# First token group computed with the weight rows outermost, and quantized tokens transposed on TensorE

## What was changed

The phases of the first group are summed with the rows of the weights outermost: a row's 24 matmuls go to all eight chunks before the next row. All eight sums stand in PSUM at once, two in a bank, each pair cleared first by a matmul with zeros. The folds, the gates of the prefix and the first group's phases come one after another, and ScalarE and VectorE take their work in that order; the gates of the second group move from the loop to between phase 1 and phase 2. The rows of W_out follow those of W_D in the stream without the first w1 blocks among them, so the ternary work begins eight slots later. The quantized tiles are transposed by eight matmuls with an identity into PSUM, cast by ScalarE and stored to HBM transposed, twelve and thirteen slots after the tile began; stage C reads them with three plain loads a group. The diff, cut to its core:

```diff
     return None
-T2_SLOT = 24 + 2 * NU
-FIN_SLOT = 16 + 2 * NU
+LOOP_SLOT = 24
+T1_SLOT = LOOP_SLOT
+FIN_SLOT = T1_SLOT + 2 * NU
+T2_SLOT = FIN_SLOT + 8
 def build_stream():
...
     s += [("bt", 0, c) for c in range(8)] + [("it", 0, c) for c in range(8)]
     s += [("xq", i, h) for i in range(NPRE) for h in range(2)]
     s += [("w", 1, c) for c in range(8)]
-    for slot in range(8, 24 * NAG):
+    s += [("xo", 1, 0), ("xo", 1, 1)]
+    s += [("w", 2, c) for c in range(8)]
+    for slot in range(LOOP_SLOT, 24 * NAG):
         g, r = divmod(slot, 24)
         if r in (10, 12) and g + 1 < NAG:
             s.append(("xo", g + 1, (r - 10) // 2))
-        if slot < 16:
-            s.append(("w", 2, slot - 8))
         if tern_at(slot):
             s.append(tern_at(slot))
     return s
...
 NSLOT = 24 * NAG
-LADDER_STEPS = 30
+LADDER_STEPS = 32
+def tile_place(t):
+    g, si = tile_group(t)
+    return 24 * (g + 1) + 9 * si
 def build_nc():
     nc = bass.Bass("TRN2", target_bir_lowering=False)
...
     def wait_slot(eng, n):
-        if n < 4:
+        if n < LOOP_SLOT + 4:
+            eng.wait_ge(z_ev, 2 * (n - LOOP_SLOT) + 2)
             return
         g, r = divmod(n - 4, 24)
         ph, m = divmod(r, 8)
         eng.wait_ge((xp_ev, y_ev, z_ev)[ph], g * 8 + m + 1)
+    def attn_out(slot, w):
+        if slot < LOOP_SLOT:
+            return ps_a[:, (slot % 8) * AW:(slot % 8) * AW + w]
+        return ps_a[:, (slot % 4) * 512:(slot % 4) * 512 + w]
+    def wait_chunk(eng, slot):
+        eng.wait_ge(attn_mm, (slot | 1) + 1 if slot < LOOP_SLOT else slot + 1)
     def wait_stream_done(eng):
         for item in STREAM[-RS:]:
...
                 sp_tern_store(sp, STREAM[n - lag][1], STREAM[n - lag][2])
     def sp_group_r1q(sp, g):
-        a0 = g * GW
         if g >= 2:
             sp.wait_ge(m1_mm, NP * (g - 1))
-        sp.wait_ge(r1q_st, 16 * (2 * g + 4))
-        for c in range(8):
-            sp.dma_start(out=r1qg[g % 2][:, c * RQW:(c + 1) * RQW],
-                         in_=r1q_hbm[a0:a0 + RQW, c * 128:(c + 1) * 128],
-                         transpose=True).then_inc(r1t_ld[g % 2], 16)
+        sp.wait_ge(r1q_st, 16 * (2 * g + 3))
+        d = r1qg[g % 2][:].rearrange("p (c t) -> p c t", c=8)
+        for j in range(3):
+            t = 2 * g + j
+            sp.dma_start(out=d[:, :, j * 128:(j + 1) * 128],
+                         in_=r1q_hbm[t * 128:(t + 1) * 128, :].rearrange(
+                             "p (c t) -> p c t", c=8)).then_inc(r1t_ld[g % 2], 16)
     def sp_stage_c(sp):
         for i in range(4):
...
             mm = pe.matmul(o, sh, ml, start=False, stop=(c == 7))
         mm.then_inc(gate_mm, 1)
+    def qt_psum(t):
+        return ps_tr[:] if t < NT - 1 else ps_t[:, 0:8 * tile_rows(t)]
+    def pe_qt(pe, t):
+        e = tile_rows(t)
+        pe.wait_ge(lad_a, LA * (t + 1))
+        if t == NT - 1:
+            pe.wait_ge(dq_cp, 3)
+        elif tile_place(t + 1) <= tile_place(t) + QT_PLACE:
+            pe.wait_ge(lad_v, LV * (t + 1) + 4)
+        if t == 0:
+            pe.wait_ge(idb_a, 1)
+        for c in range(8):
+            mm = pe.matmul(qt_psum(t)[:, c * e:(c + 1) * e], q_b[0:e, c * 128:(c + 1) * 128],
+                           s_idb[0:e, 0:e], start=True, stop=True)
+        mm.then_inc(qt_mm, 1)
     def pe_transposes(pe, t):
         g, si = tile_group(t)
         uw = tile_rows(t)
         pe.wait_ge(z_ev, 8 * (g + 1))
         if t >= 1:
             pe.wait_ge(lad_v, LV * (t - 1) + 4)
+        n = sum(tile_place(k) + QT_PLACE <= tile_place(t) for k in range(t))
+        if n:
+            pe.wait_ge(qt_ev, n)
         for m in range(8):
             c0 = m * AWM + si * 128
             tr = pe.transpose(ps_tr[0:uw, m * 128:(m + 1) * 128],
                               zS[g % 2][:, c0:c0 + uw], s_idf[:])
         tr.then_inc(tr_pe, 1)
+    def pe_first_phase(pe, ph):
+        src_h, src_l = (pB_h, pB_l) if ph == 1 else (X_hi[0], X_lo[0])
+        for k in range(8):
+            wait_used(pe, "w", ph, k)
+            if ph == 0 and k % 4 == 0:
+                pe.wait_ge(x_hi, x_index("xo", 0, k // 4) + 1)
+                wait_used(pe, "xo", 0, k // 4)
+            elif ph > 0:
+                pe.wait_ge((xp_lo, y_lo)[ph - 1], k + 1)
+            mh = src_h[:, k * AWM:k * AWM + AW]
+            ml = src_l[:, k * AWM:k * AWM + AW]
+            for m in range(8):
+                od = attn_out(m, AW)
+                wc = k * H + m * 128
+                if k == 0 and m % 2 == 0:
+                    if ph > 0:
+                        pe.wait_ge((xp_ev, y_ev)[ph - 1], m + 2)
+                    pe.matmul(ps_a[:, m * AW:(m + 2) * AW], q_b[:, 0:128], q_b[:, 0:2 * AW],
+                              start=True, stop=False)
+                pe.matmul(od, W_hi[ph][:, wc:wc + 128], mh, start=False, stop=False)
+                pe.matmul(od, W_hi[ph][:, wc:wc + 128], ml, start=False, stop=False)
+                mm = pe.matmul(od, W_lo[ph][:, wc:wc + 128], mh, start=False,
+                               stop=(k == 7 and m % 2 == 1 and ph != 1))
+                if k == 7 and ph == 1:
+                    if m == 0:
+                        pe.wait_ge(hs_lo, 1)
+                        pe.wait_ge(ca_hi, 4)
+                    mm = pe.matmul(od, CA[:, m * 128:(m + 1) * 128], hsA[0][:, 0:AW],
+                                   start=False, stop=(m % 2 == 1))
+                if k == 7:
+                    mm.then_inc(attn_mm, 1)
     def pe_chunk(pe, slot):
         g, r = divmod(slot, 24)
         ph, m = divmod(r, 8)
         g0, w = agroup(g)
-        od = ps_a[:, (slot % 4) * 512:(slot % 4) * 512 + w]
+        od = attn_out(slot, w)
         wait_slot(pe, slot)
         src_h, src_l = (pB_h, pB_l) if ph == 1 else (X_hi[g % 2], X_lo[g % 2])
         for k in range(8):
             wc = k * H + m * 128
             if m == 0:
-                if g == 0:
-                    wait_used(pe, "w", ph, k)
                 if ph == 0 and k % 4 == 0:
                     pe.wait_ge(x_hi, x_index("xo", g, k // 4) + 1)
                     wait_used(pe, "xo", g, k // 4)
...
         mm.then_inc(attn_mm, 1)
     def pe_stage_b(pe):
-        pe_chunk(pe, 0)
+        pe.wait_ge(pad_v, 1)
+        pe_first_phase(pe, 0)
         pe.wait_ge(c_early, 16 * NEARLY)
         for c in range(8):
             pe_fold_b(pe, c)
-            if c in (1, 3, 5):
-                pe_chunk(pe, (c + 1) // 2)
         pe.nop().then_inc(gt_mm, 1)
-        pe_chunk(pe, 4)
         pe.wait_ge(c_mid, 16 * NMID)
         pe_fold_rest(pe)
         pe_gates(pe, "xo", 0)
         for i in range(NPRE):
             pe_gates(pe, "xq", i)
-        for slot in range(8, NSLOT):
+        pe_first_phase(pe, 1)
+        pe_gates(pe, "xo", 1)
+        pe_first_phase(pe, 2)
+        for slot in range(LOOP_SLOT, NSLOT):
             pe_chunk(pe, slot)
             if tile_piece(slot, 0) is not None:
                 pe_transposes(pe, tile_piece(slot, 0))
+            if tile_piece(slot, QT_PLACE) is not None:
+                pe_qt(pe, tile_piece(slot, QT_PLACE))
             g, r = divmod(slot, 24)
             if r == 20 and g + 1 < NAG:
                 pe_gates(pe, "xo", g + 1)
...
         for i in range(NP * (NG + 2)):
             L, p = divmod(i, NP)
             q, g2 = L - 1, L - 2
-            if tile_piece(NSLOT + i, 0) is not None:
+            if i < LADDER_STEPS and tile_piece(NSLOT + i, 0) is not None:
                 pe_transposes(pe, tile_piece(NSLOT + i, 0))
+            if i < LADDER_STEPS and tile_piece(NSLOT + i, QT_PLACE) is not None:
+                pe_qt(pe, tile_piece(NSLOT + i, QT_PLACE))
             if i == 2 * NP:
                 pe.wait_ge(lad_v, LV * NT)
+                pe.wait_ge(qt_ev, NT - 1)
             if g2 >= 0:
                 for j in range(8 * p, 8 * p + 8):
                     pe_m2(pe, g2, j)
...
                       ).then_inc(g_fill, 1)
         v.tensor_copy(Gv[:, :, 64:80], wfgt[:].rearrange("p (c t) -> p c t", c=8)
                       ).then_inc(g_fill, 1)
-        for slot in range(5):
+        for slot in range(8):
             dve_slot(v, slot)
         v.wait_ge(gt_tr, 1)
         v.tensor_copy(Gv[:, :, 0:16], ps_g[0][:, 0:8 * S].rearrange("p (c t) -> p c t", c=8)
                       ).then_inc(g_fill, 1)
-        dve_slot(v, 5)
         v.wait_ge(bias_mm, 1)
         v.tensor_add(bG[:], ps_g[1][0:GM, 0:1], bgate[:]).then_inc(bias_v, 1)
         v.wait_ge(bias_v, 1)
         v.tensor_add(bG[0:S, :], bG[0:S, :], ps_g[1][0:S, 1:2]).then_inc(bias_v, 1)
-        for slot in (6, 7):
-            dve_slot(v, slot)
         v.wait_ge(wg_hi, 1)
         v.wait_ge(bias_v, 2)
         v.tensor_sub(WG_lo[:].rearrange("p (c t) -> p c t", c=2),
...
                     v.memset(gs[1][64:80, AWM:AWM + 2], 0.0).then_inc(setup_v, 1)
                     v.wait_ge(setup_v, 6)
                 dve_scan(v, "xq", i - 1)
+        for c in range(2):
```

(101 more changed lines are left out.)

## What the kernel has to compute

```python
xp = x @ W_in + b_in
Bx = (xp @ W_B + b_B) @ B_mat
ig = sigmoid(xp @ W_ig + b_ig); fg = sigmoid(xp @ W_fg + b_fg)
h_t = fg_t * h_(t-1) + ig_t * Bx_t              # a scan along the tokens
y = tanh(hs @ C_mat + (xp @ W_D + b_D))
y = layernorm(y @ W_out + b_out + xp) * gamma + beta
x = layernorm(x + y)
act_quant(v) = clip(round(v * s), -128, 127) / s,  s = 127 / max|v| of the token
ternary(w) = clip(round(w / mean|w|), -1, 1) * mean|w|
xq = act_quant(x)
h = silu(depthwise_conv1d(xq @ ternary(w1).T))
x = layernorm(x + act_quant(h) @ ternary(w2).T)
```

## Where the time went without the edit

| what | before |
|---|---|
| time, median of 3 | 1246.77 us (1243.85 to 1335.87) |
| the profiled execution's own time | 1242.63 us |
| its span, slowest core | 1241.1 us |
| busy, TensorE matmul | 1105.5 us (89%) |
| busy, VectorE / ScalarE | 814.1 us (66%) / 777.2 us (63%) |
| chain that ended last | PE 53%, DVE 14%, ACT 12%, issue 12%, DMA 6% |
| granted TensorE clock, span of 40 slices | 1.0 for most, 0.66 mean from 120 to 150 us |
| DMA from 0 to 30 us, and from 90 to 120 us | 243 GB/s, and 258 GB/s |

### Its profile

The page is one execution under the profiler, slowest core; times in us unless marked ns, Lnnn a source line. Parts: engine busy times, 40 slices in busy tenths (PEclk is TensorE's granted clock), DMA queues, the critical chain, the costliest instruction groups (busy, mean ns, idle before and its releaser), DMA issues.

```text
span 1241.1 us, 25999 instructions; the slowest of 8 cores (1234.9 to 1241.1 us)
## 1 busy us (share of the span) xinstructions
PE 1105.5 (89%) x8474; PEld 843.0 (68%) x8474; DVE 814.1 (66%) x1502; ACT 777.2 (63%) x1230; POOL 227.4 (18%) x375
## 2 busy tenths in 40 slices
PE   2986799999999999999997656898999989898887
PEld 0555588888889888888886534565656656565533
DVE  4216534344445747575635999999898979798840
ACT  4127546858564757657353877777686858586741
POOL 0015001112023535454320220000000001010111
PEclk9999799999999999999999889999998989899989
DMA  8558677858535786868394110201111120201012
GB/s 248 167 172 273 209 242 217 278 197 290 198 129 159 236 249 193 269 203 273 108 241 137 43 53 2 61 18 58 36 52 28 44 52 19 77 18 51 28 59 85
DMA packets 86957, 169.73 MB, mean 137 GB/s; under 512 B 33452, under 2 KB 50511, under 8 KB 86824
## 3 DMA queue, kind: packets, MB, share of 16 engines
q1 hardware_dynamic: 79184, 146.61, 38.3%
q10 hardware_dynamic: 7640, 21.47, 5.0%
HBM read 132.12 MB, written 29.64 MB: 130 GB/s over the span
## 4 chain that ended last, share of the span: by engine, by line
PE 53%; DVE 14%; ACT 12%; issue 12%; DMA 6%; POOL 1%; DVEq 1%; ACTq 1%; SPq 0%; POOLq 0%
PE ps_a L618 13%; PE ps_a L619 13%; PE ps_a L620 13%; PE ps_o L667 5%; DVE hpre L1007 4%; ACT sc_a L1300 3%; PE ps_m L686 3%; DVE sc_a L988 3%; ACT hq_b L1322 2%; DMA o_t<-r_hbm 2%; DVE sc_a L996 2%; DMA stream<-W_in 2%; ACT hact L1311 2%; DVE rmax L1051 1%; DVE hq_i L1034 1%
## 5 line engine op out<-in xcount | busy, mean ns | idle before, releaser
L686 PE MATMUL ps_m<-r1qg,w1q 128*128 128x258 bf16 x2048 | 264.2, 286 | 31.9 <-DVE hpre L1007 31.9
L686 PEld LDWEIGHTS ps_m<-r1qg,w1q 128*128 128x128 fp8e4 x2048 | 207.2, 102 | 91.4 <-issue 38.3
L667 PE MATMUL ps_o<-w2q,hq_b 128*128 128x512 fp8e4 x1024 | 241.4, 384 | 1.6 <-ACT hq_b L1322 1.6
L1300 ACT ACTIVATE sc_a<-hpre,s_convb,s_cw 128x256 f32<-128x256 f32 x256 | 138.9, 589 | 74.9 <-DVE hpre L1007 71.4
L667 PEld LDWEIGHTS ps_o<-w2q,hq_b 128*128 128x128 bf16 x1024 | 101.5, 100 | 105.1 <-issue 7.6
L618 PE MATMUL ps_a<-X_hi,Win_hi 128*128 128x256 bf16 (+1 forms) x512 | 140.2, 274 | 23.4 <-DVE Win_lo L754 23.4
L618 PE MATMUL ps_a<-pB_h,WD_hi 128*128 128x256 bf16 (+1 forms) x512 | 141.3, 276 | 11.7 <-DVE WD_lo L754 11.7
L618 PE MATMUL ps_a<-X_hi,Wout_hi 128*128 128x256 bf16 (+1 forms) x512 | 139.3, 272 | 2.9 <-DVE X_lo L962 1.8
L619 PE MATMUL ps_a<-pB_l,WD_hi 128*128 128x256 bf16 (+1 forms) x512 | 141.7, 277 | 0.0
L620 PE MATMUL ps_a<-pB_h,WD_lo 128*128 128x256 bf16 (+1 forms) x512 | 141.2, 276 | 0.0
L619 PE MATMUL ps_a<-X_lo,Win_hi 128*128 128x256 bf16 (+1 forms) x512 | 140.6, 275 | 0.0
(11 more groups left out here) (144 smaller groups left out, 1928.7 us busy)
## 6 DMA issues: line engine op xcount, KB each, us to landing
stream<-w1t_f SPq DMA_DIRECT2D x64, 512.0 KB, 6.0
stream<-w2t_f SPq DMA_DIRECT2D x64, 512.0 KB, 4.8
stream<-xo_fm SPq DMA_DIRECT2D x16, 520.0 KB, 5.9
stream<-xq_fm SPq DMA_DIRECT2D x16, 520.0 KB, 4.6
xtm<-x_tm ACTq DMA_DIRECT2D x16, 512.0 KB
r_hbm<-ab ACTq DMA_DIRECT2D x16, 512.0 KB
o_t<-r_hbm SPq DMA_DIRECT2D x16, 512.0 KB, 4.0
out_tm<-o_t SPq DMA_DIRECT2D x16, 512.0 KB, 2.8
```

The lines of the kernel that those rows point to most:

```text
L667: mm = pe.matmul(ps_o[:, nh * 512:(nh + 1) * 512], hq_b[g % 2][:, c * GW + si * 128:c * GW + si * 128 + 128], w2q[:, c * H + nh * 512:c * ...
L686: mm = pe.matmul(ps_m1[n % 2][:, i * 512:i * 512 + HW], w1q[:, c * DH + m * 128:c * DH + m * 128 + 128], r1qg[L % 2][:, c * RQW + 1:c * RQ ...
L1300: a.activation(sc_a[n % 2][:, i * GW:(i + 1) * GW], hpre[n % 2][:, i * HW + 1:i * HW + 1 + GW], AF.Identity, bias=s_convb[:, m:m + 1], sca ...
```

## Expected

TensorE was taken as the path to about 183 us and busy throughout stage B, VectorE as limiting the feed-forward opening. About 20 us gained less 8 us for transposes gave net 12 us: 1234 us, range 1218 to 1248.

## On the chip

The kernel now needs 0.88% more time.

The changed kernel takes 1256.01 us (median of 4 runs, 1254.9 to 1258.14) against 1245.97 us for the kernel before (median of 4, 1243.85 to 1335.87), a ratio of 1.0088 with a 95% interval of 1.0066 to 1.0111. It is slower by 0.9%, which is clear of the noise; 1234 us was forecast. The change does two things, and they pull in opposite directions: the new order of the first group gains about 15 us, and the transposes on TensorE lose 25 to 27 us.

The account below looks back on a forecast made before the run.

Parts of the forecast that it names:

- the first group: Group 0, up to about 183 us: filling the waits for weight rows with matmuls gains about 20 us.
- the loop of stage B: Stage B, TensorE always busy: eight added transposing matmuls a tile, 0.6 us each tile, 14 tiles, 8 us lost.
- the feed-forward stage: After stage B: said only to open limited by VectorE, 95.2 of 100 us busy; no loss given for transposes.
- The gates of the prefix: First group, after phase 0 and the folds: 13 us gained in phase 0, 2 us lost in the folds.
- Phase 0: First group: its 192 matmuls fit into the wait for rows; ends near 34 us instead of 47, 13 us gained.
- The second fold of the gate weights: First group: the two folds lose the chunks that filled their chains, 2 us lost.
- From the gates to the end of group 0: First group: phase 1 gains 10 to 12 us of its wait; phase 2 gains nothing or loses 2 us.
- its way to the other side: Stage B: TensorE waits at 14 tiles for cast or shared PSUM, 21 us; fold chains open, 4 us; 1260 us.
- The transposing loads: The quantized tokens' transposing loads that go were waited for by no row: nothing gained.

## Afterwards

### Why the prediction was wrong

The kernel became slower, 1256.0 against 1246.0 us (ratio 1.0088, 1.0066 to 1.0111), because the transposes of the quantized tokens cost about 25 us, by their matmuls, by TensorE's waits for their inputs and by ScalarE's casts, and the loads that they replace had cost nothing. With the transposing loads back and the new order kept, the profiled execution took 1229.6 us; with the transposes alone put into the kernel before, it took 1269.1 us (1.0204 times, 1.0189 to 1.0219). Against the forecast the first group gained 4.7 us less, the loop of stage B lost 5.7 us more, and the feed-forward stage, which had no term, lost 13.3 us.

**The first group: 20 us gained was forecast, 15.3 us came (182.5 to 167.2 us, median of the cores).** The mechanism was right: the waits for rows of W_in and W_D fell from 23.4 and 11.7 us to 14.3 and 0.8. The gates of the prefix were to start 11 us earlier and start 7.7 us earlier (84.5 to 76.8 us). Phase 0, the W_in products, was put at 34 us and ends at 37.8: the first row was waited for 14.3 and not 13 us, the four matmuls that clear the sums take 1.2 us, and the first dozen matmuls started 0.21 us apart, where the later ones started 0.11 apart, 1.3 us more. Two of that dozen, in the chain of the changed kernel (start us, us, what):

```profile
14.87 0.21 PE ps_a L671
15.08 0.21 PE ps_a L672
```

The second fold of the gate weights ran slower too. Two windows show it, of the changed kernel (length, busy of PE, PEld, DVE, ACT, POOL, clock, DMA share, GB/s):

```profile
56.00:73.00 17.00, 16.86 (x38) 5.54 (x35) 0.30 (x2) 0.00 (x0) 0.00 (x0) 0.83 0.56 182
```

and of the kernel before, with the fold between chunks:

```profile
61.00:84.00 23.00, 20.10 (x98) 10.04 (x94) 3.03 (x8) 3.34 (x5) 0.00 (x0) 1.00 0.55 179
```

The fold's float32 matmuls took 16.7 us, where the three pieces of before took 13.9 (5.31, 5.15 and 3.45 us in the chain); on the eight cores of the changed kernel it took 15.4 to 16.9 us. From the gates to the end of group 0 8.1 us were gained (98.1 to 90.0 us, medians), where 10 were forecast.

**The loop of stage B: 8 us lost was forecast, 13.7 us came (477.2 to 490.9 us).** The matmuls were priced a little high: 0.45 us a tile of 128 tokens, 6.3 us in 14 tiles, against 0.6 and 8 us. What was left out is the place. A group has two tiles and 24 slots, of 24 matmuls or so each, and slots 8 to 15 are phase 1, whose sums ScalarE turns into the tanh that phase 2 multiplies. The even tile's transposes come at slot 12, in the middle of phase 1, and wait for VectorE to read the odd tile out of the same PSUM tile. These are TensorE's waits for both in the changed kernel, from 185 to 665 us (total us, times, longest):

```profile
PE ps_tr L631 <- DVE t_s L984: 4.1, 6, 0.9
PE ps_a L701 <- DVE X_lo L1063: 3.1, 6, 1.5
```

On the median of the cores, summed over groups 1 to 7, slot 12 takes 5.0 us more than the added matmuls explain. The even tile's cast, 1.02 us on ScalarE, then stands between the tanh of phase 1, and slot 16, which needs the last of them, takes 3.3 us longer in all, 1.5 of which are there in the new order without the transposes too. The prediction did name both waits, as its way to the other side, at 21 us in stage B; they were about 7 us there. That its 1260 us for that case lies near the measured time is chance. Moving the even tiles to slot 15, with the cast in phase 2, brought the loop to 483.2 us with the same matmuls, and slots 12 and 16 back at or below what they take without the transposes. Moving all tiles by a single slot brought it to 495.1 us on the six cores at full clock: the cast was still in phase 1, and nearer to its end.

**The feed-forward stage: nothing was forecast, 13.3 us came (5.3 and 5.1 us in its first two groups, 2.9 in the rest).** This is the step that failed. The prediction said of this stage only that VectorE limits it, and gave the transposes there no term. But three of the 17 tiles are transposed there, and while TensorE waits for VectorE's `t_s`, its read of the next tile (18.8 us in two waits), or for ScalarE's `q_b`, the quantized tile (8.4 us), the `ps_m` products that stand behind don't start, and VectorE, which was busy for 95.2 of 100 us, has nothing to evict and falls to 85.1. With these three tiles two steps later and nothing else changed, the first two groups took 53.9 and 68.9 us (53.9 and 67.9 before, 59.2 and 73.0 in the changed kernel), and the kernel 1244.2 to 1247.7 us. So TensorE's idle third of this stretch (66.8 of 100 us busy before) paid for the work, but not for the waits. Of the last 2.9 us of the stage 1.5 lie in its third group, 60.8 us before and 62.3 now. They belong to the transposes, for that group took 60.9 us with the transposing loads back and 62.1 us with the transposes alone; by what way stays open, and they stayed with the later place.

The Trainium skill, PSUM — Partial Sum Buffer, "Engine vs sequencer instructions", says that matmuls start and complete in program order. The trace agrees: behind the longest of these waits, 10.6 us, no `ps_m` product ran ahead.

**The transposing loads: nothing gained was forecast, and nothing was.** With them back, the first two groups of the feed-forward stage are at 53.9 and 67.9 us again, the loop is at 477.6. Their issue takes 1.2 us each on SyncE's queue. In the kernel before, the view of these 64 loads lists no engine that waited for one; their row in it (ns min/median/max, first and last start us):

```profile
L478 SPq DMA_TRANSPOSE r1qg<-r1q_hbm x64: 1103/1222/4794, 618.4 to 1067.0; - x64
```

The Trainium skill, VectorE: DVE Perf Modes, "Rules for kernel authors", advises TensorE for a 128 by 128 transpose if it may end in PSUM, and the DMA otherwise. By itself a transpose is indeed cheap in this trace, 0.45 us for eight; in this kernel the loads were off the path, TensorE wasn't, and the measurement decides for the loads.

### What to carry to other kernels

A transfer that no one waits for is free; moving its work to the engine that sets the time costs at least that work, 6.3 us of matmuls here, however short each piece is. An instruction put into an in-order queue costs what it waits for, and also holds up what stands behind it: look where its inputs are made, and place it after the last of them has been done for a while, outside of the stretch where the other engines' work ends last. When a wait is moved, look for it at the next synchronization before calling it gone; one slot later made it longer here, three slots later removed it. Even so placed, with the last three tiles two steps later as well, the transposes left the kernel at 1238.0 us, and the loads had it at 1229.6.

### What the runs showed of the hardware that was not expected

With all tiles of the loop one slot later, two of eight cores ran a long stretch at a lower granted clock, without a pause in their work. The windows of core 6, and then of core 0 of the same execution:

```profile
150.00:310.00 160.00, 159.57 (x1229) 133.39 (x1227) 60.13 (x105) 89.69 (x164) 19.96 (x40) 0.81 0.63 193
```

```profile
150.00:310.00 160.00, 157.56 (x1458) 140.83 (x1457) 62.73 (x117) 104.28 (x188) 23.32 (x45) 1.00 0.72 224
```

In 160 us core 6 made 1,229 matmuls and core 0 1,458. The 0.81 lies between the clock's two levels, 1.2 and 2.4 GHz, and it isn't a mixture of them: the clock of core 6 reads so in each step of 20 us, and matmuls of 256 columns started 0.13 us apart throughout, against 0.11 at full clock. It also ended with TensorE as busy as before:

```profile
170.00:190.00 20.00, 20.00 (x155) 16.76 (x153) 9.69 (x19) 8.46 (x17) 1.04 (x3) 0.81 0.45 137
...
290.00:310.00 20.00, 19.79 (x155) 16.27 (x154) 7.60 (x12) 15.90 (x30) 1.17 (x4) 0.81 0.71 226
310.00:330.00 20.00, 20.00 (x186) 17.96 (x184) 5.34 (x11) 11.72 (x19) 3.15 (x5) 0.98 0.73 232
```

Right before, from 140 to 150 us, both cores had the same clock of 0.83 and were busy for about 8 of 10 us; what makes two cores stay low and six not is open. In four of this kernel's five executions the cores with a lower clock, 0.93 on the mean of the span, are two neighbours or two such pairs: 6 and 7, 0 and 1 with 6 and 7, 6 and 7 again, 0 and 1. Other kernels with the new order had executions 20 to 30 us above the rest, with two or four neighbours at 0.94; those were not profiled, so that it is the same is not shown.

In the changed kernel the clock fell to 0.50, the lower level, from 56 to 60 us, after a stretch from 52 to 56 us in which TensorE was busy for 2.5 of 4 us with small matmuls and waits between the two folds. In the kernel before, chunks stood between the pieces of the folds, and the clock read 1.00 from 29 to 84 us.
